# Differing zero rows for filling keys, a later place for the unused-slot products, and router normalization on VectorE

### Which function is being tuned?

```
xn  = layernorm(x)                                   # 6250 x 256
x   = x + gnn(xn) + attention(xn)
x   = x + moe(layernorm(x))                          # 8 experts, top 2

gnn:  h = xn @ W                                     # 100000 edges + self loops
      w = dinv[src] * dinv[dst] * (src != dst)
      out[src] += w * h[dst]
moe:  logits = xt @ Wr + br;  top 2 of softmax, weights normalized
      xe = layernorm(xt) * ln_g[e] + ln_b[e]
      y  = gelu(xe @ W1[e] + b1[e]) @ W2[e] + b2[e]  # 256 -> 1024 -> 256
      out = sum of weight * y over the two experts
```

### Which lines change?

Three parts. The 190 filling keys a partition that no group can need get a source that differs by lane and place and a destination among the 256 zero rows; before, all named row 6,400 as source and destination. They are made ahead of the wait for the list counts. VectorE makes the router's normalized tiles, between its statistics and variances of the groups, and the variances of the second group come ahead of the first group's scales. The first product of slot tile 1 comes ahead of the wait for the unused-slot operands. Also, a wait for the store of the expert numbers ahead of the one-hot tables is gone, and two small operations on `last_end` are done earlier.

```diff
+            ch.add(pool.iota(spare_src, pattern=[[LANES, KEYS - EC - FILLS * NGR]], base=PAD, channel_multiplier=0))
...
             dve.sem_inc(counts_ready, 1)
+            ch.link(ts(spare_src, spare_src, lane, ALU.add))
+            ch.link(ts(spare_dst, spare_src, GN - 1, ALU.bitwise_and))
+            ch.add(ts(spare_dst, spare_dst, float(NT * P), ALU.add))
+            ch.add(ts(spare_src, spare_src, CODE, ALU.logical_shift_left))
+            ch.sync()
+            ch.link(tt(spare_dst, spare_dst, spare_src, ALU.bitwise_or))
+            ch.add(ts(keysI[0][:, EC + FILLS * NGR:KEYS], spare_dst, FLAG, ALU.bitwise_or))
             dve.wait_ge(lists_ready, 1)
...
-            ch.add(dve.memset(fill[:, FILLS * NGR:KEYS - EC], float(NGR)))
...
-            ch.link(ts(keysI[0][:, EC:KEYS], fill, float(GN * ((1 << CODE) + 1)), ALU.mult))
-            ch.link(ts(keysI[0][:, EC:KEYS], keysI[0][:, EC:KEYS], FLAG, ALU.bitwise_or))
+            filled = keysI[0][:, EC:EC + FILLS * NGR]
+            ch.link(ts(filled, fill[:, 0:FILLS * NGR], float(GN * ((1 << CODE) + 1)), ALU.mult))
+            ch.link(ts(filled, filled, FLAG, ALU.bitwise_or))
...
-                dve.sem_inc(norm2_ready, 1)
+
+            def normalize_again(t):
+                j = t // 2
+                if t % 2 == 0 and j >= 4:
+                    dve.wait_ge(x2T_ps, j - 3)
+                    dve.wait_ge(xs_out[j % 4], 16 * (j // 4))
+                ts(xs2[j % 4][:, t % 2, :], acc[:, t, :], rstd2[:, t:t + 1], ALU.mult, nmr2[:, t:t + 1], ALU.add).then_inc(xs_ready, 1)

             statistics(LGROUPS[0])
             variances(LGROUPS[0])
             for k, g in enumerate(LGROUPS):
                 if k + 1 < len(LGROUPS):
                     statistics(LGROUPS[k + 1])
+                if k == 0:
+                    variances(LGROUPS[1])
                 scales(k, g)
-                if k + 1 < len(LGROUPS):
+                if 0 < k < len(LGROUPS) - 1:
                     variances(LGROUPS[k + 1])
+                for t in g:
+                    normalize_again(t)
...
-            dve.wait_ge(slot_e_out, 16)
             for g in range(PICKS // PC):
                 slot_digits(g, g % 2)
...
             roots(0)
-            for k, g in enumerate(LGROUPS):
-                act.wait_ge(norm2_ready, k + 1)
-                for t in g:
...
-                    cp(xs2[j % 4][:, t % 2, :], acc[:, t, :], ACT.Identity, scale=rstd2[:, t:t + 1], bias=nmr2[:, t:t + 1]
-                       ).then_inc(xs_ready, 1)
...
+            roots(1)
+            for j in range(NPAIR):
+                transposed_x2(j)
+                if j > 0:
+                    transposed_logits(j - 1)
+                if 2 * j + 2 in (LGROUPS[0].stop, LGROUPS[1].stop):
+                    roots(2 if 2 * j + 2 == LGROUPS[0].stop else 3)
             transposed_logits(NPAIR - 1)
...
             inputs(1, 1)
+            first_product(1, 1)
             pe.wait_ge(spare_ready, 1)
             for e in range(E):
                 last = mm(B[5][:, 2 * e:2 * e + 2], reached[:, e, :], ones_2, start=True, stop=True)
             last.then_inc(spare_ps, 1)
-            step(0, 0)
+            inputs(2, 2)
+            second_product(0, 0)
```

More of the change, by code:

```diff
@@ L82 @@
 assert len(EARLY) == len(SWAPS) and HG == 4 and HIST_END < NT - 1 and CT_DVE % 7 == 0
+assert PAD % GN == 0 and PAD + LANES * (KEYS - EC) < 1 << CODE and GN <= 2 * P
 assert KEYS >= EC + FILLS * NGR and CPAD * RPC >= NROWS * P and 4 * P >= NBK * (RPC - 1)
@@ L222, in gps_layer @@
         fill = piece(W2A, S2 + KEYS, KEYS - EC)
+        spare_src, spare_dst = (piece(W1A, S1 + 1400 + 220 * k, KEYS - EC - FILLS * NGR, I32) for k in range(2))
         lane_cols = [piece(SMALL, 1200 + k, 1) for k in range(14)]
@@ L326, in gps_layer @@
         w1_in, w2_in, lnb_in, b2_in = [sem(f"w1_in{s}") for s in range(4)], sem("w2_in"), sem("lnb_in"), sem("b2_in")
-        router_in, norm2_ready = sem("router_in"), sem("norm2_ready")
+        router_in = sem("router_in")
         x2T_ps, x2T_ready, logit_ps = sem("x2T_ps"), sem("x2T_ready"), sem("logit_ps")
@@ L1081, in _ @@
             dve.wait_ge(gates_T_ps, 1)
+            ch.link(ts(last_end, exp_tiles, 0.0, ALU.is_gt))
+            ch.link(tt(last_end, last_end, exp_i, ALU.mult))
             dve.tensor_copy(gates_T, B[6][0:NT, 0:TOPK * P]).then_inc(gates_T_ready, 1)
@@ L1119, in _ @@
             ch.add(ts(slots_1, iota[:, 0:ST], 1.0, ALU.add))
-            ch.add(ts(last_end, exp_tiles, 0.0, ALU.is_gt))
             ch.add(dve.memset(ones_2, 1.0))
@@ L1123, in _ @@
             ch.add(ts(offset_f, offset_f, pcol, ALU.subtract))
-            ch.add(tt(last_end, last_end, exp_i, ALU.mult))
             ch.sync()
```

### What does the profiler show before the change?

The page is one execution under the profiler, slowest core; times in us unless marked ns, Lnnn a source line. Parts: engine busy times, 40 slices in busy tenths (PEclk is TensorE's granted clock), DMA queues, the critical chain, the costliest instruction groups (busy, mean ns, idle before and its releaser), DMA issues.

```text
span 2421.4 us, 50709 instructions
## 1 busy us (share of the span) xinstructions
PE 2176.5 (90%) x11974; PEld 1741.6 (72%) x11975; DVE 1228.0 (51%) x2160; ACT 1156.3 (48%) x2830; POOL 1365.6 (56%) x1379
## 2 busy tenths in 40 slices
PE   2999999888899999999999995768999999999998
PEld 1667776676666666666666663328999999999997
DVE  8897885566666666666666665453212222222221
ACT  4564224666666666666666663922223223233232
POOL 3524770777777777777777773003454454454453
PEclk9999789999999999999999999858999999999999
DMA  4000003333333333333333346537666666666663
GB/s 150 1 17 12 4 4 120 105 106 104 106 105 105 105 104 106 104 105 105 105 105 104 106 118 67 186 124 242 190 174 181 186 175 183 184 176 186 180 177 77
DMA packets 135355, 290.30 MB, mean 120 GB/s; under 512 B 28452, under 2 KB 76768, under 8 KB 135171
## 3 DMA queue, kind: packets, MB, share of 16 engines
q0 software_dynamic: 68736, 140.65, 24.3%
q1 hardware_dynamic: 66563, 149.00, 18.8%
HBM read 253.61 MB, written 34.37 MB: 119 GB/s over the span
## 4 chain that ended last, share of the span: by engine, by line
PE 66%; issue 8%; DVE 8%; DVEq 7%; POOL 7%; DMA 2%; ACT 0%; ACTq 0%; POOLq 0%; SPq 0%
PE B L1596 16%; PE B L1492 15%; PE B L1605 15%; POOL BIG L513 7%; PE B L1376 5%; DVE ACC L559 4%; PE B L1416 3%; DVEq L888 3%; PE B L1393 2%; PE B L1385 2%; PE B L1382 2%; DMA BIG<-table,W2A 2%; DVEq L880 2%; PE B L1565 2%; PE B L1465 1%
## 5 line engine op out<-in xcount | busy, mean ns | idle before, releaser
L513 POOL DMA_INDIRECT BIG<-table,W2A x848 | 801.8, 946 | 309.6 <-issue 226.0
L559 DVE TENSOR_TENSOR ACC<-ACC,B 128x512 f32 x848 | 583.2, 688 | 406.0 <-PE B L1492 296.8
L1161 ACT ACTIVATE BIG<-B,SMALL 128x128 f32<-128x128 f32 (+1 forms) x889 | 251.1, 387 | 531.8 <-PE B L1596 531.8
L1492 PE MATMUL B<-BIG,W2A 128*128 128x256 f32 x1696 | 417.7, 390 | 77.0 <-DVE ACC L559 50.6
L1492 PE MATMUL B<-BIG 128*128 128x256 f32 x1696 | 414.7, 389 | 46.9 <-DMA BIG<-table,W2A 19.2
L1492 PEld LDWEIGHTS B<-BIG,W2A 128*128 128x128 f32 x1696 | 291.8, 189 | 179.5 <-issue 152.6
L1492 PEld LDWEIGHTS B<-BIG 128*128 128x128 f32 x1696 | 300.2, 190 | 153.1 <-issue 112.6
L1596 PEld LDWEIGHTS B<-BIG,W1A 128*128 128x128 f32 x3360 | 396.0, 194 | 6.7 <-DVE BIG L562 1.4
L1596 PE MATMUL B<-BIG,W1A 128*128 128x128 f32 x3360 | 396.7, 277 | 1.0 <-DVE BIG L562 1.0
L1605 PE MATMUL B<-W2A,BIG 128*128 x1680 | 380.1, 379 | 0.7 <-DVE BIG L559 0.7
L533 POOL DMA_INDIRECT out_dram<-BIG,SMALL x105 | 170.5, 1623 | 343.5 <-DVE BIG L562 343.5
(11 more groups left out here) (249 smaller groups left out, 2058.4 us busy)
## 6 DMA issues: line engine op xcount, KB each, us to landing
W1A<-in_w SPq DMA_DIRECT2D x105, 1024.0 KB, 6.6
BIG<-table,W2A POOLq DMA_INDIRECT x848
W2A<-in_w SPq DMA_DIRECT2D x1, 8192.0 KB, 28.1
token_x<-BIG SPq DMA_DIRECT2D x24, 256.0 KB, 2.1
out_dram<-ACC SPq DMA_DIRECT2D x1, 6144.0 KB
W2A<-in_x SPq DMA_DIRECT2D x1, 3584.0 KB, 12.9
table<-ACC SPq DMA_DIRECT2D x2, 1792.0 KB, 7.7
W2A<-in_x SPq DMA_DIRECT2D x1, 2560.0 KB
```

What stands on the lines that cost most here:

```text
L513: pool.indirect_dma_start(G[h][:, u, :], None, table, bass.IndirectOffsetOnAxis(ap=dst_T[:, c:c + 1], axis=0)).then_inc(gath[h][u // 2], 16)
L559: return dve.tensor_tensor(o, a, b, op)
L1161: return nc.scalar.activation(o, i, fn, **kw)
L1492: last = mm(B[u][:, k * D:(k + 1) * D], OH[h % 2][:, u, k * P:(k + 1) * P], G[h][:, u, :], start=True, stop=True)
```

### How long did it take before?

| | busy us | share of span |
|---|---|---|
| TensorE (PE) | 2176.5 | 90% |
| VectorE (DVE) | 1228.0 | 51% |
| ScalarE (ACT) | 1156.3 | 48% |
| GpSimd (POOL) | 1365.6 | 56% |

### What was predicted before the run?

Four things were taken to set the time: GpSimd's gather queue, the router, the slot tables' store wait and VectorE's unused-slot chain. Sum: -14 + 5 - 3 - 5.5 = -17.5 us, giving 2408 us, range 2400 to 2418.

### Faster or slower?

About level: a run takes 0.3% less time than it did.

The changed kernel takes 2417.59 us (median of 20 runs, 2414.11 to 2421.2) against 2424.76 us before: ratio 0.997, interval 0.9963 to 0.9977. It is faster by 0.3%, 7.2 us, where 17.8 us were forecast from the first three runs of before. The profiled execution took 2416.14 us, its span is 2414.4 us (2421.4 us before).

The account below looks back on a forecast made before the run.

Parts of the forecast that it names:

- Taking a product of 6.08 us out from behind a wait: Expert stage: the second first-layer product would run under VectorE's chain for unused slots, not after it; about -5.5 us.
- VectorE's added work for the filling keys: Aggregation: it would fall into 3.2 us in which VectorE waits for TensorE anyway; cost nothing.
- The router's loss: Router: VectorE normalizes in series with its statistics; second group some 3 us later, third stalls 2 to 3 us; +5 us.
- the tail's gain: Aggregation's end: with differing rows in the last 33 or so chunks, the gather backlog should vanish; about -14 us.
- The rival that neighbouring rows are as slow as one row: Aggregation tail: distinct neighbouring zero rows served as slowly as one; with router stalls of some 12 us, about 2430 us.
- That GpSimd's queue of gathers runs without a gap to its last issue: Aggregation: GpSimd's row gathers set the time, one per 1.25 us without a gap until 1481.1 us.
- Taking the normalizing from ScalarE: Router: buys no rate, as TensorE starts a pair of tiles every 1.76 us and never waits for ScalarE.
- The slot tables: Building the slot tables: the 2.88 us wait for the store of the expert numbers goes; -3 us.

### Why the prediction failed in size

The direction and the largest cause were right. The predicted 2408 us lies 9.6 us below the measured 2417.59 us, which is just inside the range of 2400 to 2418 us, but the gain was forecast at more than twice its size: 17.5 us against 7.2 us. Two steps failed. Taking a product of 6.08 us out from behind a wait was to give back 5.5 us, and gave 1.3 us. VectorE's added work for the filling keys was to cost nothing, and made the aggregation 2.5 us longer. The router's loss and the tail's gain were mis-sized by 1.6 and 1.1 us. Each of the three parts was also run alone on the kernel before: the filling keys took 11.0 us off, the router's part added 5.6 us, the unused-slot products took 2.5 us off. Together that is about 8 us off, near the 7.2 us of the whole. Stage by stage:

**The repeated zero row: right cause, 14 us forecast, 12.9 us measured at the tail.** This is the main cause of the measured gain. With nothing but the filling keys made to differ, the kernel took 2414.95 us against 2425.91 us (ratio 0.9957, 0.9944 to 0.9969), and from the last gather issued to the router's first statistics it took 7.5 us instead of 20.4 us. The 14 us were about the whole difference between 17.12 and 2.81 us to land; once the gathers are quick, the stage ends with VectorE's adds, one every 1.05 us, and no longer with the last gather. A gather of 128 copies of one row of 1 KB kept the DMA engines at a share of 0.82 for 80 GB/s; with 128 different rows the share is 0.38 for 105 GB/s. The rival that neighbouring rows are as slow as one row is excluded by that.

**What I had not seen: the new instructions moved VectorE's aggregation loop.** I had priced VectorE's extra work for the keys at nothing, as it falls into a wait of 3.2 us. Its duration does, but it also moves what stands behind it in the program. The added instructions stand ahead of a loop that is passed 48 times, and with the loop five instructions further along, each step takes 20.35 us instead of 20.24 us. The kernel before with only five drains in front of the loop (instructions that wait for VectorE's earlier work and compute nothing) shows the same 20.36 us and took 2428.58 us (ratio 1.0018, 1.0008 to 1.0028). That GpSimd's queue of gathers runs without a gap to its last issue was read rightly from the kernel before, but it does not hold for the changed one. The queue takes 1.25 us a gather, 20.0 us a step, while VectorE already took 20.24 us, and GpSimd was living off its lead. Before, the time from a gather's issue to the add of its rows grew from 7 to 17 us and the loop ended. With 20.35 us a step it reaches 21 us, and from there on GpSimd has to wait for TensorE: eight gathers start 0.2 to 0.4 us late each, and first to last issue grew from 1058.9 to 1061.4 us. Together the aggregation gave 10.4 us, not 14 us.

The Trainium skill, in Runtime: NRT & Kernel Launch, Instruction fetch mechanics, says that each engine's sequencer fetches its instructions in blocks while it executes, and that crossing a block is mostly hidden. That would fit a short stall tied to a place in the program. Here it is 0.12 us per pass; a running add hides it in the kernel before, and nothing hides it in the change. That it is a fetch was not shown, only that it keeps its place in the program when the loop is moved by 5 and by 60 instructions.

**The router: right mechanism, +5 us forecast, +6.6 us measured.** Taking the normalizing from ScalarE bought no rate: TensorE's pairs stay 1.76 us apart. VectorE's serial work delayed the start by 1.2 us, the second group by 3.1 us in all and the end by 6.4 us in the kernel that had this part alone, which took 2431.55 us (ratio 1.0021, 1.0012 to 1.0031). The +5 us were some 3 us for the second group's tiles and a stall of 2 to 3 us for the third's. In the change the second group came 3.5 us later, and the third added 3.1 us. Of these only 1.61 us were TensorE's wait; behind it the granted clock fell to 0.57 from 1527 to 1530 us, mostly the lower of its two levels (1.2 GHz), and one pair took 3.12 us in place of 1.76 us. The Trainium skill, in TensorE: Matmul & The Clock Gate, Part 1, describes a clock gate that throttles TensorE by default and is released by activity; the trace agrees, with a clock of 1.00 before that idle time, 0.57 after it, and 1.00 again from 1530 us.

**The slot tables: -3 us forecast, -2.9 us measured, for the wrong reason.** I had put it down to the deleted wait for the store of the expert numbers. The kernel with the router's part alone still has that wait and spends the same 29.32 us between the router's end and the first token product as the change, against 32.18 us before. The earlier issue of the 8 MB weight load, which the router's part brings (8.35 us ahead of the router's end in place of 3.43 us), lets the store land in time: 6.9 us after its issue in place of 10.7 us. The deleted wait is worth nothing once that load is earlier; what it is worth alone was not tried.

**The unused-slot products: -5.5 us forecast, -1.3 us measured.** The second first-layer product, 6.08 us, had started only after VectorE's chain of operations for the unused slots; moved under that chain, it was to give about 5.5 us. This is the step that missed by most. The product does run under the chain, and at full clock in 3.84 us. But the time from the unused-slot products to the first product of slot tile 2 went only from 9.96 to 8.64 us, because three things came up in its place: a gap ahead of the second product of slot tile 0, in which TensorE's sequencer reads the tile's expert number for 1.12 us and which the long product had covered (1.52 us from the start of tile 2's transposes to that product, 0.22 us before); the second product itself at 5.40 us instead of 3.62 us, as TensorE had idled for 1.65 and 1.11 us and its granted clock was then 0.66 from 1645 to 1650 us (0.50 in its middle); and 1.5 us in which TensorE waits for VectorE, which makes the row numbers before the inputs of tile 2 and then reads an expert number itself (1.05 us). From start to start, where the second product before took 3.45 us: -6.06 + 1.30 + (5.40 - 3.45) + 1.50 = -1.3 us. With only the order on VectorE changed, so that it makes tile 2's inputs before the row numbers, the stretch fell to 7.05 us and no further, so the clock and the gap are the larger part. That kernel took 2415.41 us (ratio 0.9956, 0.9942 to 0.9969), which its interval does not set apart from the change.

Of the 10 us that were missed, the aggregation holds 3.6, the router 1.6 and the unused-slot products 4.2; most of the remainder is the spread of the first stage.

### What carries over to other kernels?

Let padding of a gather name different rows, even if all are zeros: one repeated row cost 12.9 us in some 33 gathers here. When an engine seems to set a stage because it never waits, look at whether it is living off a lead; the period of a step on VectorE (20.24 us against 20.0 us for 16 gathers) told which was slower. A product taken out from behind a wait gives back less than its time if TensorE was slow because it had idled: the slow clock stays and falls on the next product.

### What did the hardware show that was not expected?

- A gather of 128 rows that are one and the same takes the DMA engines far longer than 128 different rows: with 80 GB/s a share of 0.82, with 105 GB/s a share of 0.38, and 17.12 us to land for the last of them against 2.81 us for one of the tail with different rows.
- A stall of 0.12 us per pass of a loop on VectorE keeps its place in the program: it stands ahead of the 95th, the 90th and the 35th of the loop's 155 instructions as the loop was moved by 0, 5 and 60 instructions, and under a running add it costs nothing. What it is was not found. Five drains ahead of the loop cost 0.18% (interval 0.08% to 0.28%).
- A small store behind an 8 MB load took 9.4 to 11.0 us to land when issued 21.1 us after the load (four kernels), and 6.9 to 7.3 us when issued 26.0 us after it (four kernels).
- Reading one number from on-chip memory into a register took TensorE's sequencer 1.12 us and VectorE's 1.05 us at the start of the expert stage of the changed kernel, with nothing to cover them; VectorE's next such read took 0.31 us.
